# Decoder layer on one core: a second bank for transposed probabilities, two stages of the order moved, and another split of the softmax of 8 cross units

### What is the reference?

```python
x = _layernorm(x + self_attention(x))      # learned relative positions: softmax(q k / sqrt(8) + pos) v, then proj
x = _layernorm(x + cross_attention(x, ctx_1024))   # causal: softmax(where(causal, q k / sqrt(8), -inf)) v, then wo
x = _layernorm(x + ffn(x))                 # 64 experts, 8 of them by token, and a shared one
...
# ffn: relu2(xf @ wu) @ wd for every expert, weighted by the routing; relu2(x) = square(relu(x))
```

### Which lines change?

The transposed probabilities take banks 3 and 7 in turn, so that the transpose of unit U waits for the copy of unit U - 2, not U - 1. Bank 7 had held the turned outputs; these move to the projection's bank 2, and the turned tokens from bank 2 to bank 6. NORM, TOKENS and USE come one step later, TURNED goes and ScalarE copies the turned output at step TURN. The order inside a step changes on TensorE, ScalarE and VectorE. For the 8 odd units among the first 16 of cross attention, VectorE subtracts the maximum from the scores, and ScalarE raises all 512 columns in one instruction without a bias.

```diff
@@ -57,7 +57,7 @@
 
 
 
-GATHERED, BACK, TURN, TURNED, PROJ, LOG, NORM, TOKENS, USE = 6, 8, 9, 8, 10, 10, 11, 12, 13
+GATHERED, BACK, TURN, PROJ, LOG, NORM, TOKENS, USE = 6, 8, 9, 10, 10, 12, 13, 14
 
 BATCHES = [(range(0, 2), 1.35), (range(2, 4), 2.7), (range(4, 6), 1.4), (range(6, 8), 1.4)]
 ROUTE0 = [NG * (NB + seqs[-1]) + USE + 1 for seqs, _ in BATCHES]
...
@@ -87,7 +87,7 @@
 
 
 
-BS, BX, BP, BO, BM, BN = (1, 4, 0), 2, 3, 5, 6, 7
+BS, BX, BP, BO, BM, BN = (1, 4, 0), 2, (3, 7), 5, 6, 7
 BH = (0, 1, 3, 4)
 PREP_BANKS = [0, 1, 2, 3, 4, 6, 7]
 
...
@@ -140,6 +140,11 @@
 def probs_by_vector(U):
 
     return U % 4 != 3 if U < NU else U % 4 == 0
+
+
+def shifted_by_vector(U):
+
+    return NU <= U < NU + 4 * NG and U % 2 == 1
 
 
 def head_of(g, h4):
...
@@ -747,10 +752,10 @@
 
             def transpose_probs(U):
                 pe.wait_ge(exp_done, U + 1)
-                if U >= 1:
-                    wait_probs(U - 1)
+                if U >= 2:
+                    wait_probs(U - 2)
                 for h4 in range(GH):
-                    last = nc.tensor.transpose(ps[BP][:, h4 * L:(h4 + 1) * L],
+                    last = nc.tensor.transpose(ps[BP[U % 2]][:, h4 * L:(h4 + 1) * L],
                                                probs[:, U % 3, h4 * L:(h4 + 1) * L], ident[:, :])
                 last.then_inc(probst_ready, 1)
 
...
@@ -784,15 +789,11 @@
             def turn_outputs(B):
                 pe.wait_ge(on_ready, B + 1)
                 if B >= 1:
-                    pe.wait_ge(ont_out, B)
-                nc.tensor.transpose(ps[BN][:, 0:128], o_norm[:, B % 2, :], ident[:, :]).then_inc(ont_ready, 1)
+                    pe.wait_ge(mom_ready, B)
+                nc.tensor.transpose(ps[BX][:, 0:128], o_norm[:, B % 2, :], ident[:, :]).then_inc(ont_ready, 1)
 
             def output_projection(B):
                 pe.wait_ge(ont_out, B + 1)
-                if B >= 1:
-                    pe.wait_ge(mom_ready, B)
-                if B >= 1:
-                    pe.wait_ge(xt_out, B)
                 w = w_t[:, 3, :] if B < NB else wc_t[:, 3, :]
                 nc.tensor.matmul(ps[BX][:, 0:D], on_t[:, B % 2, :], w, start=True, stop=True)\
                     .then_inc(proj_ready, 1)
...
@@ -800,16 +801,13 @@
             def turn_tokens(B):
                 pe.wait_ge(x_norm, B + 1)
                 src = (x1_tok if B < NB else x2_tok)[:, B % NB, :]
-                pe.wait_ge(mom_ready, B + 1)
-                nc.tensor.transpose(ps[BX][:, 0:D], src, ident[:, :]).then_inc(xt_ready, 1)
+                pe.wait_ge(on_ready, min(B + 2, 2 * NB))
+                nc.tensor.transpose(ps[BM][:, 0:D], src, ident[:, :]).then_inc(xt_ready, 1)
 
             def use_tokens(B):
 
                 b = B % NB
                 pe.wait_ge(xt_out, B + 1)
-                pe.wait_ge(on_ready, min(B + 2, 2 * NB))
-                if B >= 1:
-                    read_tokens(B - 1)
                 if B < NB:
                     nc.tensor.matmul(ps[BM][:, 0:L], wc_t[:, 0, :], x1_t[:, b % 2, :], start=True, stop=True)\
                         .then_inc(q_ready, 1)
...
@@ -823,8 +821,6 @@
 
                 if f == 0:
                     pe.wait_ge(exp_done, STAGES - 2)
-                else:
-                    pe.wait_ge(ont_out, 2 * NB)
                 for n in range(HB):
                     last = nc.tensor.transpose(ps[(4, BN)[f]][0:E, n * L:(n + 1) * L], root[:, n, :], ident[:, :])
                 last.then_inc(ct_ready, 1)
...
@@ -896,12 +892,12 @@
                     back(at_step(s, BACK))
                 if at_step(s, TURN) is not None:
                     turn_outputs(at_step(s, TURN))
+                if at_step(s, TOKENS) is not None:
+                    turn_tokens(at_step(s, TOKENS))
+                if 0 <= s - LT < STAGES:
+                    transpose_probs(s - LT)
                 if at_step(s, PROJ) is not None:
                     output_projection(at_step(s, PROJ))
-                if 0 <= s - LT < STAGES:
-                    transpose_probs(s - LT)
-                if at_step(s, TOKENS) is not None:
-                    turn_tokens(at_step(s, TOKENS))
                 if at_step(s, USE) is not None:
                     use_tokens(at_step(s, USE))
                 if 0 <= s - LV < STAGES and (s - LV) % 2 == 1:
...
@@ -974,6 +970,9 @@
 
             def exps(U):
                 act.wait_ge(max_ready, U + 1)
+                if shifted_by_vector(U):
+                    nc.scalar.activation(probs[:, U % 3, :], probs[:, U % 3, :], ACT.Exp).then_inc(exp_done, 1)
+                    return
                 if U >= 3:
                     act.wait_ge(probst_ready, U - 2)
                 for h4 in range(GH):
...
@@ -986,7 +985,7 @@
                 act.wait_ge(probst_ready, U + 1)
                 if U >= 3:
                     act.wait_ge(pv_done, U - 2)
-                nc.scalar.copy(probs_t[:, U % 3, :], ps[BP][:, :]).then_inc(pt_out_a, 1)
+                nc.scalar.copy(probs_t[:, U % 3, :], ps[BP[U % 2]][:, :]).then_inc(pt_out_a, 1)
 
             def outputs_out(B):
                 act.wait_ge(pv_done, NG * (B + 1))
...
@@ -998,7 +997,7 @@
                 act.wait_ge(ont_ready, B + 1)
                 if B >= 2:
                     act.wait_ge(proj_ready, B - 1)
-                nc.scalar.copy(on_t[:, B % 2, :], ps[BN][:, 0:128]).then_inc(ont_out, 1)
+                nc.scalar.copy(on_t[:, B % 2, :], ps[BX][:, 0:128]).then_inc(ont_out, 1)
 
             def log_variance(B):
 
...
@@ -1021,8 +1020,8 @@
                     act.wait_ge(task_done, len(TASKS))
                 dst = x1_t[:, b % 2, :] if B < NB else x2_t[:, b * L:(b + 1) * L]
                 if B >= NB:
-                    nc.scalar.copy(x2_hi[:, b * L:(b + 1) * L], ps[BX][:, 0:D])
-                nc.scalar.copy(dst, ps[BX][:, 0:D]).then_inc(xt_out, 1)
+                    nc.scalar.copy(x2_hi[:, b * L:(b + 1) * L], ps[BM][:, 0:D])
+                nc.scalar.copy(dst, ps[BM][:, 0:D]).then_inc(xt_out, 1)
 
             def queries_out(B):
                 b = B % NB
...
@@ -1084,8 +1083,8 @@
 
             for s in range(STEPS):
                 k = s - MOE0
-                if at_step(s, LOG) is not None:
-                    log_variance(at_step(s, LOG))
+                if at_step(s, TURN) is not None:
+                    turned_out(at_step(s, TURN))
                 if at_step(s, TOKENS) is not None:
                     tokens_out(at_step(s, TOKENS))
                 if at_step(s, USE) is not None:
...
@@ -1096,10 +1095,10 @@
                     weights_out(CT.index(s - 1))
                 if 0 <= s - LT < STAGES and not probs_by_vector(s - LT):
                     probs_out(s - LT)
+                if at_step(s, LOG) is not None:
+                    log_variance(at_step(s, LOG))
                 if at_step(s, GATHERED) is not None:
                     outputs_out(at_step(s, GATHERED))
-                if at_step(s, TURNED) is not None:
-                    turned_out(at_step(s, TURNED))
                 if at_step(s, LOG) is not None:
                     deviation(at_step(s, LOG))
                 if s < STAGES:
...
@@ -1205,14 +1204,22 @@
                 dve.wait_ge(scores_ready, U + 1)
                 if U >= 4:
                     dve.wait_ge(exp_done, U - 3)
-                nc.vector.tensor_reduce(neg_max[:, U % 4, :], ps[BS[U % 3]][:, :].rearrange("p (h j) -> p h j", h=GH),
-                                        AX.X, ALU.max, negate=True).then_inc(max_ready, 1)
+                s4 = ps[BS[U % 3]][:, :].rearrange("p (h j) -> p h j", h=GH)
+                if shifted_by_vector(U):
+                    link(nc.vector.tensor_reduce(neg_max[:, U % 4, :], s4, AX.X, ALU.max, negate=True))
+                    dve.wait_ge(probst_ready, U - 2)
+                    nc.vector.tensor_tensor(probs[:, U % 3, :].rearrange("p (h j) -> p h j", h=GH), s4,
+                                            neg_max[:, U % 4, :].unsqueeze(2).broadcast_to([128, GH, L]), ALU.add)\
+                        .then_inc(max_ready, 1)
+                else:
+                    nc.vector.tensor_reduce(neg_max[:, U % 4, :], s4, AX.X, ALU.max, negate=True)\
+                        .then_inc(max_ready, 1)
 
             def probs_out(U):
                 dve.wait_ge(probst_ready, U + 1)
                 if U >= 3:
                     dve.wait_ge(pv_done, U - 2)
-                nc.vector.tensor_copy(probs_t[:, U % 3, :], ps[BP][:, :]).then_inc(pt_out_v, 1)
+                nc.vector.tensor_copy(probs_t[:, U % 3, :], ps[BP[U % 2]][:, :]).then_inc(pt_out_v, 1)
 
             def normalise(B):
 
...
@@ -1252,7 +1259,7 @@
                     dve.wait_ge(logit_exp, seqs[-1] + 1)
                     dve.wait_ge(ld["corr"], 16)
                     if q == 2:
-                        dve.wait_ge(ont_out, 2 * NB)
+                        dve.wait_ge(pt_out_a, probs_copied(STAGES - 1)[1])
                     if q == 3:
```

(8 more changed lines are left out.)

### Where does the old version spend its time?

How to read it: one execution, slowest core, us unless ns; L and a number is a source line. 1 busy time by engine, 2 the same in 40 slices (tenths; PEclk the granted TensorE clock), 3 DMA queues, 4 the chain that set the end, 5 groups by cost and what they waited for, 6 DMA issues and landing times.

```text
span 297.2 us, 6022 instructions
## 1 busy us (share of the span) xinstructions
PE 259.1 (87%) x1912; PEld 203.1 (68%) x1912; DVE 201.8 (68%) x556; ACT 218.3 (73%) x593; POOL 140.6 (47%) x135
## 2 busy tenths in 40 slices
PE   4989999899999988888878549989998999999980
PEld 2589998677777765666655426458876888788860
DVE  2698736777777778666799993477897556845424
ACT  7462651877777789999889666778788888698850
POOL 4018003300011149574560000559999898699970
PEclk9999999999999999999999997999999999999996
DMA  6609310797323215666640000685664497496201
GB/s 121 170 9 412 105 44 4 176 275 227 99 64 90 83 39 123 162 181 174 172 132 2 0 3 3 158 201 164 197 169 120 124 234 194 127 241 183 85 0 35
DMA packets 52243, 37.94 MB, mean 128 GB/s; under 512 B 15794, under 2 KB 43124, under 8 KB 52212
## 3 DMA queue, kind: packets, MB, share of 16 engines
q1 hardware_dynamic: 52212, 37.57, 46.8%
HBM read 30.48 MB, written 7.08 MB: 126 GB/s over the span
## 4 chain that ended last, share of the span: by engine, by line
PE 54%; ACT 12%; POOL 12%; issue 10%; DVE 8%; DMA 1%; POOLq 1%; SPq 0%; DVEq 0%; ACTq 0%
PE bank L718 16%; POOL unit_lo L629 12%; PE bank L702 10%; PE bank L753 7%; ACT probs L980 6%; PE bank L763 5%; PE bank L735 4%; ACT probs_t L989 3%; PE bank L651 2%; PE bank L741 2%; PE bank L658 1%; DVE neg_max L1208 1%; DMA x_tok<-in_x 1%; PE bank L646 1%; PE bank L861 1%
## 5 line engine op out<-in xcount | busy, mean ns | idle before, releaser
L629 POOL TENSOR_TENSOR unit_lo<-unit,unit_hi 128x512 fp32r<-128x512 f32 x68 | 86.8, 1301 | 40.7 <-ACT unit_hi L1072 39.4
L980 ACT ACTIVATE probs<-bank,neg_max 128x128 f32<-128x128 f32 x256 | 73.2, 393 | 5.1 <-DVE neg_max L1208 4.9
L1339 DVE SCALAR_TENSOR_TENSOR scaled<-bank,roots 128x512 f32<-128x512 f32 x64 | 43.8, 687 | 28.7 <-PE bank L718 24.3
L1208 DVE TENSOR_REDUCE neg_max<-bank 128x4 f32<-128x512 f32 x64 | 43.9, 687 | 24.8 <-PE bank L741 20.9
L753 PE MATMUL bank<-ident,probs 128*128 128x128 f32 x256 | 39.9, 279 | 18.6 <-ACT probs_t L989 15.5
L1071 ACT ACTIVATE unit<-scaled 128x512 f32<-128x512 f32 x68 | 42.8, 630 | 17.5 <-DVE scaled L1339 17.0
L753 PEld LDWEIGHTS bank<-ident,probs 128*128 128x128 f32 x256 | 28.4, 141 | 28.7 <-ACT probs L980 17.4
L1072 ACT ACTIVATE unit_hi<-scaled 128x512 fp32r<-128x512 f32 x68 | 42.0, 617 | 0.0
L741 PE MATMUL bank<-k_bd,q_stk 128*128 128x512 f32 x64 | 34.0, 531 | 0.0
L702 PE MATMUL bank<-spread,rel_t 128*128 128x128 f32 x256 | 28.9, 275 | 0.0
L702 PEld LDWEIGHTS bank<-spread,rel_t 128*128 128x128 f32 x256 | 28.7, 192 | 0.1
(11 more groups left out here) (199 smaller groups left out, 462.5 us busy)
## 6 DMA issues: line engine op xcount, KB each, us to landing
roots<-root_dram SPq DMA_DIRECT2D x60, 256.0 KB, 4.5
q_stk<-q_dram SPq DMA_DIRECT2D x16, 128.0 KB, 3.0
k_bd<-k_dram SPq DMA_DIRECT2D x32, 64.0 KB, 2.6
incoming<-in_L_ffn_up_w SPq DMA_DIRECT2D x4, 512.0 KB, 4.9
q_stk<-qc_dram SPq DMA_DIRECT2D x16, 128.0 KB, 3.2
k_bd<-kc_dram SPq DMA_DIRECT2D x32, 64.0 KB, 2.5
incoming<-in_L_ffn_down_w SPq DMA_DIRECT2D x4, 512.0 KB, 4.1
k_dram<-k_hi SPq DMA_DIRECT2D x2, 512.0 KB, 3.4
```

Source lines behind the costliest of these rows:

```text
L629: nc.gpsimd.tensor_tensor(unit_lo[:, k % R], unit[:, k % 3], unit_hi[:, k % R], ALU.subtract).then_inc(lo_ready, 1)
L980: last = nc.scalar.activation(probs[:, U % 3, h4 * L:(h4 + 1) * L], ps[BS[U % 3]][:, h4 * L:(h4 + 1) * L], ACT.Exp, bias=neg_max[:, U % 4, ...
L1208: nc.vector.tensor_reduce(neg_max[:, U % 4, :], ps[BS[U % 3]][:, :].rearrange("p (h j) -> p h j", h=GH), AX.X, ALU.max, negate=True).then_ ...
L1339: ins = nc.vector.scalar_tensor_tensor(scaled[:, k % 3], h, 0.0, roots[:, n % ROOT_RING, c % ROOTS], ALU.max, ALU.mult)
```

### How long did it take before?

| what | us |
|---|---|
| time, median of 3 runs (lowest, highest) | 298.11 (297.36, 299.08) |
| the profiled execution's own time | 299.01 |
| its span | 297.2 |
| TensorE busy (PE) | 259.1 (87%) |
| VectorE busy (DVE) | 201.8 (68%) |
| ScalarE busy (ACT) | 218.3 (73%) |
| GpSimd busy (POOL) | 140.6 (47%) |

### What was expected?

Limits taken: TensorE in the self half, ScalarE in the first cross half, VectorE in the last cross units. Terms of 2.7, 3.0 and 0.3 us, together 6.0, gave 298.1 - 6.0 = 292.1 us, between 287.5 and 298.0.

### Faster or slower?

Change in run time: -3.5%.

The changed kernel takes 287.76 us (median of 4 runs, 286.78 to 288.78), beside 297.74 us for the kernel before (4 runs): a ratio of 0.9646, 95% interval 0.9605 to 0.9688. That is about 10 us less, where 6.0 us were forecast, at the very bottom of the stated range. The profiled executions took 286.78 us and 299.01 us, so the traces differ by a little more (12.2 us of span) than the medians do.

The account below looks back on a forecast made before the run.

Parts of the forecast that it names:

- the sum for the units behind the first 16 cross units: Last cross units: VectorE's work stays, and routing starting one step later pushes a little past the attention, 0.3 us.
- That TensorE bounds the self half: Self half: TensorE's idle share, 1.73 us of 20 over some 46 us, is 4.0 us to win; 2.7 taken.
- TensorE's wait for the one bank: Self half: TensorE stands 4.4 us, in 8 times, until the one bank of transposed probabilities is emptied.
- ScalarE's wait for the turned output: Self half: ScalarE stands 8.8 us, in 7 times, asking for the transpose one step before TensorE issues it.
- The term of the first cross half: First cross half: ScalarE's work falls from 29.1 to 24.4 us, TensorE's 25.8 becomes the floor; at most 5.2, 3.0 taken.
- The strongest way to the other side: ScalarE waiting 0.7 us for the variance in each of 16 sequences: 11 us lost, time 303 us; slower had chance 0.11.

### Why was the prediction too small: the second bank is worth the whole gain?

The kernel went from 297.74 to 287.76 us, a ratio of 0.9646 (0.9605 to 0.9688). The main cause is the second bank for transposed probabilities. With it alone, in the old order, without the shifted units, the kernel takes 286.02 us (ratio 0.9602, 0.9542 to 0.9662); with all of the change but this bank it takes 296.87 us (0.9951, 0.9914 to 0.9987). The direction was forecast rightly, the size, 6.0 us, was not, and of the reasons only some held. What failed above all is the sum for the units behind the first 16 cross units: it allowed 0.3 us, and the traces have 4.7 us, as the bank was left out of it. A unit is one sequence and four heads; units 0 to 31 are self attention, 32 to 63 cross attention.

- **That TensorE bounds the self half, and that its idle time (1.73 us in 20) is what can be won: right, and sized too small.** The forecast counted 46 us of this half, put the idle time at 4.0 us and took 2.7. The half takes 57.77 us, with 4.7 us idle. The changed kernel won 3.8 us, from 57.77 to 53.93, and the second bank alone 5.3 us, to 52.46, with TensorE busy 51.72 of it; its busy time fell by 1.3 us too (from 53.06, with 562 instructions in both), so the idle time was not quite the limit.
- **That TensorE's wait for the one bank lies on a loop (ScalarE raises late, copies late, TensorE transposes late): right, and under-read.** The forecast read it in the self half alone (4.4 us in 8 times). In the cross units of the kernel before, from 118 to 180 us, the same wait is 11.1 us in 15 times, up to 2.6 us long, and it is gone in the changed kernel. The bank was entered in no term of the cross half.
- **That ScalarE's wait for the turned output (8.8 us in 7 times) lies on that loop too: right for the kernel before, but it did not have to go.** In the chain of waits of the kernel before, ScalarE's exps start when that output comes (at 88.24 us, then 88.41), and the copy and TensorE's transposes into the one bank follow (89.71, 90.34). With the second bank alone TensorE no longer stands at the end of this loop: 7.2 us of ScalarE's wait stay, and the kernel is as fast as with the full change. Moving that copy to the step in which its transpose is issued, behind ScalarE's copy of probabilities and with the bank kept, costs 6.7 us (292.73 against 286.02 us), as TensorE's weight loads then wait for the copy, 5.7 us in 8 times. There the engine that asked early and stood ready had kept the projection on time. The changed kernel puts the copy first in its step, and ScalarE's wait is 0.9 us.
- **The term of the first cross half, 3.0 us: the size nearly met by luck (30.74 to 28.19 us, 2.6 us), the cause wrong.** It was put down to the 8 shifted units, in which VectorE subtracts the maximum and ScalarE raises 512 columns at once. Without them the same units take 28.31 us, and the whole kernel 288.31 us (0.9706, 0.9659 to 0.9752), which can't be told from the changed kernel. The durations were forecast well: the one exp of 512 columns takes 0.63 to 0.72 us, the four pieces 1.13 to 1.19 beside it, and the subtraction 0.69. ScalarE also was the fullest engine there without the shift, 26.95 us of 28.31, and has 3.7 us less to do with it. What the forecast left out, as the chains of waits have it, is that the work goes onto a path: VectorE now makes maximum and subtraction, another maximum, a copy and the residual in a row, and ScalarE waits for their end (3.0 us from 118 to 140 us, 0.4 us without the shift). VectorE's idle 34% did not make that free. No run tried this path alone. The Trainium skill, Perfetto Trace Analysis, Optimizing Scalar/DVE Operations, says that grouping into larger operations can improve throughput if the engine is saturated. The traces agree on the instruction (0.63 to 0.72 us for 1.13 to 1.19) and on the engine's load; on the kernel's time the grouping brought nothing that can be measured.
- **The term for the units behind these 16, 0.3 us, was the mis-sized one: 4.7 us.** The forecast argued that VectorE's work bounds the last 16 units (9.01 us busy of 10), and that this work stays. From unit 48 to the end the kernel before takes 158.14 us and the changed kernel 153.47; the second bank alone takes 153.18, and one bank with all the rest 157.04. So the bank brings most of it here too. VectorE was busy 29.64 of the 34.18 us from unit 48 to the last scores before, and 27.92 of 30.07 afterwards: 2.4 of its 4.5 idle us went, and its instructions there fell from 119 to 104, as part of the routing moved behind the last unit. Nor was all of its busy time work: in the kernel before one instruction takes 2.16 us beside a GpSimd instruction, where it takes 0.23 by itself, and units 52 to 55 take 9.23 us, where the sequences around them take 7.6. So part of what these units won in the traces comes from where that meeting falls, and not from the bank. With the routing of the kernel before started one step later the meeting is gone, those units take 7.81 us, and the whole kernel takes 297.86 us (0.9982, 0.9946 to 1.0019), no measurable difference. A share of 90% busy is not a bound where other engines wait for each other in the gaps, and where part of the share is itself standing.
- **The strongest way to the other side did occur, at a smaller price.** The forecast feared that ScalarE would wait 0.7 us in each sequence for the variance, as projection and residual now stand behind the transposes and the copy. ScalarE waits 8.0 us in 8 times for the moments from 64 to 118 us, 1.0 us each. The chain of waits passes through it:

```profile
87.49 0.30 DVE stats L1242
...
88.03 0.02 ACT ln_var L1006
...
89.06 0.89 ACT probs L979 x3
...
89.99 0.66 PE bank L758 x4
```

Four self units take 7.42 us in the changed kernel (81.40 to 88.82) and 7.14 us with the second bank in the old order (80.70 to 87.84), 0.28 us more per sequence and not the 0.7 us that was feared. Over the whole kernel the intervals of the two overlap, so that the new order costs something beside the second bank is shown by the self half of one trace each, 53.93 against 52.46 us, and not by the times. With one bank and without the shifted units the new order is worth 1.9 us (296.05 us, 0.9935, 0.9905 to 0.9966). Why it helps there was not tried further.

The stretch from unit 60 to the end is 1.7 to 2.5 us shorter than before in the changed kernel and in every variant but that of the routing alone, with one bank or two (131.18 to 131.98 us against 133.66). The bank alone has it in the old order, and one bank has it in the new; its cause stays open. It does not lie in the experts, which take 110.2 to 110.9 us from their first product to the end in every trace.

### What carries over to other kernels?

Where one engine fills a single bank and another empties it before the next fill, look for that wait in every stage, not only in the one where it is named first, and try the second buffer by itself before anything else: here it gave the whole gain. A loop of waits needs to be opened at one link only: the wait of an engine that asked early lay on it, stayed nearly as long, and cost nothing once the bank had opened the loop elsewhere. Before moving such a request, look at who would be waiting then. A busy share of 90% names the limit only if its idle tenth isn't part of a loop that the change opens.

### What did the runs show of the hardware?

A VectorE instruction that reads and writes plain memory can stand until a GpSimd instruction ends. In the kernel before (start, us, engine, line):

```profile
145.63 2.37 POOL L613 TENSOR_TENSOR w_lo<-incoming,w_hi 128x1024 fp32r<-128x1024 f32 x1
145.92 2.16 DVE L1258 TENSOR_SCALAR r_one<-r_exp 128x128 f32<-128x128 f32 x1
```

VectorE's instruction, started 0.29 us after GpSimd's, ends at 148.08, and GpSimd's at 148.00. The same instruction in the changed kernel meets only the last 0.22 us of a GpSimd instruction, which ends at 139.84, and takes 0.29 us:

```profile
139.62 0.29 DVE L1265 TENSOR_SCALAR r_one<-r_exp 128x128 f32<-128x128 f32 x1
```

There the layer norm is caught instead, 1.87 us from 133.90 to 135.77 beside a GpSimd instruction from 133.31 to 135.67. Where nothing runs on GpSimd, the routing's instruction takes 0.23 us and the layer norm 0.34. The maxima, which read a bank, kept their 0.6 to 0.7 us, and a reciprocal of 128x128 from memory to memory takes 0.95 us beside a GpSimd instruction (from 140.02 in the changed kernel) as it does with none beside it (from 148.19 in the kernel before). The Trainium skill, SBUF — State Buffer, Who interferes with whom, describes it as a port pair that the two engines share and that the first to issue holds for its whole instruction; these traces agree that the later one stands for the whole of the other. With one bank and the rest of the change a layer norm starts at 123.66, 0.08 us before a GpSimd instruction, and still ends only behind it, at 126.17 against 126.10, so the starts in the records do not always tell which was first. Both kernels have several such meetings among the cross units, and where they fall moves with the timing. In the kernel before, the one shown stands on the chain of waits and goes with 1.6 us of the 9.23 us that units 52 to 55 take; with it gone, by a later routing, the kernel's time is the same (0.9982, 0.9946 to 1.0019).
